# Squared deviations from the total instead of the negative mean, in a decoder layer with its engine orders chosen anew

**Trace summary.** One profiled execution on the slowest core, in us unless ns is written; L12 is line 12 of the kernel. 1 busy time (PEld: TensorE's weight loads), 2 busy tenths in 40 slices (PEclk: granted clock), 3 DMA queues, 4 the chain that ended last, 5 costly groups with the idle time before them and its releaser, 6 DMA issues.

```text
span 150.8 us, 4766 instructions
## 1 busy us (share of the span) xinstructions
PE 134.4 (89%) x1737; PEld 91.3 (61%) x1737; DVE 132.4 (88%) x421; ACT 115.8 (77%) x319; POOL 100.6 (67%) x212
## 2 busy tenths in 40 slices
PE   6999999999997999999999989998998988996440
PEld 1955747465763547775685756775676766664230
DVE  0228999999988899998999999999999999999972
ACT  3245656767894587979998999979999899978940
POOL 4020262518854657758889789799989899998542
PEclk9999999999999999999999999999999999999997
DMA  4889944150279305542283137856576962102222
GB/s 145 242 266 325 286 166 110 38 137 2 56 204 208 99 0 152 151 137 58 58 238 91 35 63 152 261 127 179 120 236 108 125 172 57 35 4 70 76 71 70
DMA packets 24713, 19.33 MB, mean 128 GB/s; under 512 B 13169, under 2 KB 20209, under 8 KB 24689
## 3 DMA queue, kind: packets, MB, share of 16 engines
q1 hardware_dynamic: 24400, 18.76, 47.3%
q10 hardware_dynamic: 288, 0.26, 0.5%
HBM read 14.16 MB, written 2.10 MB: 108 GB/s over the span
## 4 chain that ended last, share of the span: by engine, by line
PE 50%; DVE 18%; POOL 13%; ACT 9%; issue 6%; DMA 2%; POOLq 0%
PE banks L839 11%; DVE x L2131 7%; PE banks L886 6%; PE banks L859 6%; PE banks L893 6%; POOL probs L419 5%; ACT probs L1486 4%; PE banks L845 4%; PE banks L913 4%; POOL rstd L413 4%; PE banks L876 3%; PE banks L900 3%; POOL ve L408 2%; PE banks L869 2%; PE banks L800 2%
## 5 line engine op out<-in xcount | busy, mean ns | idle before, releaser
L419 POOL TENSOR_SCALAR_AFFINE_SELECT probs<-probs 128x512 f32<-128x512 f32 x64 | 41.1, 661 | 8.0 <-ACT probs L1486 7.4
L2131 DVE TENSOR_REDUCE x<-banks 128x4 f32<-128x512 f32 x64 | 41.7, 679 | 2.2 <-PE banks L869 2.1
L1486 ACT ACTIVATE probs<-banks 128x512 f32<-128x512 f32 x64 | 34.9, 602 | 3.9 <-PE banks L886 3.6
L413 POOL TENSOR_TENSOR rstd<-ve,power 128x1 f32<-128x1 f32 x48 | 27.8, 583 | 2.8
L839 PE MATMUL banks<-w_in,xT_s 128*128 128x512 f32 x60 | 28.4, 601 | 0.0
L1504 ACT ACTIVATE dev<-r,neg 128x256 f32<-128x256 f32 x41 | 21.0, 515 | 2.4 <-DVE neg L2104 2.4
L893 PE MATMUL banks<-probs,vals 128*32 128x128 f32 x512 | 19.5, 278 | 0.7 <-ACT probs L1486 0.3
L886 PE MATMUL banks<-x1T,keys 32*128 32x128 f32 x512 | 18.8, 283 | 1.1 <-ACT yT_s L1474 0.4
L886 PEld LDWEIGHTS banks<-x1T,keys 32*128 32x128 f32 x512 | 15.7, 186 | 5.8 <-DVE x L2131 2.3
L408 POOL TENSOR_SCALAR ve<-spread 128x1 f32<-128x1 f32 x48 | 10.2, 213 | 13.1 <-ACT dev L1504 9.9
L859 PE MATMUL banks<-w_out,yT_s 128*128 128x256 f32 x64 | 17.1, 389 | 0.0
(11 more groups left out here) (87 smaller groups left out, 254.1 us busy)
## 6 DMA issues: line engine op xcount, KB each, us to landing
keys<-ctxK SPq DMA_DIRECT2D x16, 256.0 KB, 4.1
vals<-ctxV SPq DMA_DIRECT2D x16, 256.0 KB, 3.6
xT_s<-xT SPq DMA_DIRECT2D x16, 128.0 KB, 3.2
x_s<-x SPq DMA_DIRECT2D x16, 128.0 KB, 3.3
out<-res SPq DMA_DIRECT2D x16, 128.0 KB, 2.5
fv_s<-ffn_vT SPq DMA_DIRECT2D x1, 256.0 KB, 3.7
woT_s<-w_oT SPq DMA_DIRECT2D x1, 256.0 KB, 4.1
fw_s<-ffn_wT SPq DMA_DIRECT2D x1, 256.0 KB, 4.8
```

The lines of the kernel that those rows point to most:

```text
L413: nc.gpsimd.tensor_tensor(rstd[i][n % RING][:], ve[i][n % RING][:], power[:], ALU.pow).then_inc(rstd_done[i], 1)
L419: nc.gpsimd.affine_select(out=part, in_=part, compare_op=ALU.is_ge, fill=0.0, base=0, pattern=[[0, GH], [1, TOK]], channel_multiplier=-1). ...
L1486: nc.scalar.activation(probs[n % RING][:, c, :, :].rearrange("p g q -> p (g q)"), p[SCORES[n][c]][:], ACT.Exp, scale=HD ** -0.5).then_inc( ...
L2131: nc.vector.tensor_reduce(x1[n % X1R][:, c::GH, HD], p[APPROX[n][c]][:].rearrange("p (h k) -> p h k", h=GH), AX.X, ALU.max, negate=True).t ...
```

**Timings so far.**

- median of 3 runs: 151.88 us (151.87 to 153.0)
- profiled execution, first to last instruction: 150.8 us; no other time of this execution is recorded
- TensorE busy: 134.4 us (89%)
- VectorE busy: 132.4 us (88%), 421 instructions
- ScalarE busy: 115.8 us (77%), 319 instructions
- GpSimd busy: 100.6 us (67%), 212 instructions
- chain that ended last, by engine: PE 50%; DVE 18%; POOL 13%; ACT 9%; issue 6%; DMA 2%
- granted TensorE clock, mean: 0.995 of full speed

**Reference program.**

```python
def _layernorm(x, axis=-1, eps=1e-05):
    m = jnp.mean(x, axis=axis, keepdims=True)
    v = jnp.var(x, axis=axis, keepdims=True)
    return (x - m) / jnp.sqrt(v + eps)
...
    def _L0_attn_ref(x, W_q, W_kv, W_o):
        ...
        q = (x @ W_q.T).reshape(B, S, H, hd)
        kv = (x @ W_kv.T).reshape(B, S, H, hd)
        qf = jnp.fft.fft(q, axis=-1)
        kvf = jnp.fft.fft(kv, axis=-1)
        qf = _l2_normalize_complex(qf)
        kvf = _l2_normalize_complex(kvf)
        kvf = jnp.cumsum(kvf, axis=1)
        qv = qf * kvf
        values_hat = jnp.fft.ifft(qv, axis=-1).real.astype(x.dtype)
        return values_hat.reshape(B, S, D) @ W_o.T
...
    def _L0_ffn_ref(x, weight, rram_variation):
        ...
        x_q = ternary_quantize(x, TH_X, SC_X)
        w_q = ternary_quantize(weight, TH_W, SC_W)
        w_rram = w_q + rram_variation
        return jnp.einsum('bsd,od->bso', x_q, w_rram)
    x = _layernorm(x + _L0_attn_ref(x, L0_attn_W_q, L0_attn_W_kv, L0_attn_W_o), axis=-1)
    x = _layernorm(x + _L0_xattn_ref(x, ctx_2048, ctx_2048), axis=-1)
    x = _layernorm(x + _L0_ffn_ref(x, L0_ffn_weight, L0_ffn_rram_variation), axis=-1)
    return x
```

**Change tried.** The squared deviations are computed as (total - 256 r)^2 from the total itself, and the variance is scaled by 1/256^3 in place of 1/256. The negative mean, still needed for the normalisations, moves from VectorE to GpSimd. Residuals always lie in SBUF; the option to leave some of the second and third in PSUM is gone. The PSUM banks, the order of every engine's list and the order of the loads are other ones. The share of the operations that may run on either of two engines changes: VectorE takes five results, three first normalisations, one copy of the transposed output and one comparison more, and makes eight shifts less; ScalarE and GpSimd have as many less of these. Two more transposes of the quantised input go by DMA and two fewer by TensorE.

```diff
@@ tables
-IN_PSUM = ((0, 0, 0, 0, 0, 0, 0, 0, 0, 0, 0, 0, 0, 0, 0, 0),
-           (0, 0, 0, 0, 0, 0, 0, 0, 0, 0, 0, 0, 0, 1, 1, 1),
-           (0, 0, 0, 0, 0, 0, 0, 0, 0, 0, 1, 0, 1, 0, 1, 1))
...
         def residual(n, i):
-            if IN_PSUM[i][n]:
-                return pv(n)[:, :, 0:HD] if i == 1 else heads(p[(ATT, None, FFN)[i][n]][:, 0:DIM])
-            return heads((r1, r2, r3)[i][n % len((r1, r2, r3)[i])][:])
+            return heads((r1, r2, r3)[i][n % RING][:])
...
@@ SyncE, first loads
             sp.dma_start(first_s[:], kv_dft).then_inc(in_first, 16)
             load_xT(0)
+            load_x(2)
+            sp.dma_start(ident_s[:], ident).then_inc(in_ident, 16)
+            load_x(1)
             sp.dma_start(wq_s[1][:], w_q[1]).then_inc(in_q[1], 16)
+            load_x(5)
+            load_xT(3)
+            load_vals(4)
+            load_x(3)
             load_xT(1)
...
@@ GpSimd
-                nc.gpsimd.tensor_scalar(ve[i][n % RING][:], spread[i][n % RING][:], 1.0 / DIM, LN_EPS, ALU.mult,
+                nc.gpsimd.tensor_scalar(ve[i][n % RING][:], spread[i][n % RING][:], 1.0 / DIM ** 3, LN_EPS, ALU.mult,
                                         ALU.add).then_inc(ve_done[i], 1)
...
+            def negative_mean(n, i):
+
+                nc.gpsimd.tensor_scalar(neg[i][n % RING][:], total[i][n % RING][:], -1.0 / DIM, None, ALU.mult
+                                        ).then_inc(neg_done[i], 1)
...
+            pool.wait_ge(added[2], 15)
+            negative_mean(14, 2)
             pool.wait_ge(var[2], 15)
             variance(14, 2)
             pool.wait_ge(ve_done[2], 15)
             root(14, 2)
             pool.wait_ge(var[2], 16)
             variance(15, 2)
+            negative_mean(15, 2)
             pool.wait_ge(ve_done[2], 16)
             root(15, 2)
...
@@ ScalarE
-                nc.scalar.activation(heads(dev[i][n % RING][:]), residual(n, i), ACT.Square, bias=neg[i][n % RING][:],
-                                     accum_out=spread[i][n % RING][:]).then_inc(var[i], 1)
+                nc.scalar.activation(heads(dev[i][n % RING][:]), residual(n, i), ACT.Square, bias=total[i][n % RING][:],
+                                     scale=-float(DIM), accum_out=spread[i][n % RING][:]).then_inc(var[i], 1)
...
-            act.wait_ge(neg_done[2], 16)
+            act.wait_ge(added[2], 16)
             deviations(15, 2)
...
@@ VectorE
-            def negative_mean(n, i):
-
-                nc.vector.tensor_scalar(neg[i][n % RING][:], total[i][n % RING][:], -1.0 / DIM, None, ALU.mult).then_inc(neg_done[i], 1)
...
```

More of the change, by code:

```diff
@@ L190, in decoder_layer @@
[L190 to L193, removed]
+        in_first, in_kv, in_idft, in_wo, in_upto, in_ident = (
+            sem(n) for n in ("in_first", "in_kv", "in_idft", "in_wo", "in_upto", "in_ident"))
+        in_pairs, in_fw, in_fv, warm_ready, power_set, x1_clear = (
+            sem(n) for n in ("in_pairs", "in_fw", "in_fv", "warm_ready", "power_set", "x1_clear"))
@@ new lines, in decoder_layer @@
+        above_done_pool, xq_done, xqT, xqT_copied, ffn, out_ready = (
+            sem(n) for n in ("above_done_pool", "xq_done", "xqT", "xqT_copied", "ffn", "out_ready"))
+        out_ready_dve, mask_go = (
+            sem(n) for n in ("out_ready_dve", "mask_go"))
+        in_q, x1T_b_in, xqT_in, stored, folded_kv, folded_q = (
+            [sem(f"{n}{i}") for i in range(2)] for n in ("in_q", "x1T_b_in", "xqT_in", "stored", "folded_kv", "folded_q"))
+        w_kv_ready, w_q_ready = (
+            [sem(f"{n}{i}") for i in range(2)] for n in ("w_kv_ready", "w_q_ready"))
@@ L195, in decoder_layer @@
+        added, neg_done, var, ve_done, rstd_done, shift_done = (
+            [sem(f"{n}{i}") for i in range(3)] for n in ("added", "neg_done", "var", "ve_done", "rstd_done", "shift_done"))
+        maxed, exps, masked, pv_done = (
+            [sem(f"{n}{i}") for i in range(4)] for n in ("maxed", "exps", "masked", "pv_done"))
+        xT_in, x_in, keys_in, vals_in = (
+            [sem(f"{n}{i}") for i in range(6)] for n in ("xT_in", "x_in", "keys_in", "vals_in"))
         block = stack.enter_context(nc.Block())
@@ L308, in _ @@
+            load_x(15)
+            sp.wait_ge(out_ready_dve, 1)
+            store(0)
+            sp.wait_ge(scored, 5)
+            load_keys(10)
+            sp.wait_ge(x1_b_done, 9)
+            transpose_x1_b(7)
+            sp.wait_ge(out_ready_dve, 2)
+            store(1)
+            sp.wait_ge(approx, 7)
+            transpose_x1_b(8)
+            transpose_xq(2)
+            load_vals(9)
+            sp.wait_ge(pv_done[2], 5)
+            load_vals(10)
             sp.wait_ge(xq_done, 4)
@@ new lines, in _ @@
+            pool.wait_ge(var[0], 8)
+            variance(7, 0)
+            pool.wait_ge(added[0], 9)
+            negative_mean(8, 0)
+            pool.wait_ge(ve_done[0], 8)
+            root(7, 0)
+            pool.wait_ge(added[2], 1)
+            negative_mean(0, 2)
+            pool.wait_ge(straight, 11)
+            y_real(10)
+            pool.wait_ge(var[0], 9)
+            variance(8, 0)
+            pool.wait_ge(var[2], 1)
+            variance(0, 2)
+            pool.wait_ge(ve_done[0], 9)
@@ new lines, in _ @@
+            root(8, 0)
+            pool.wait_ge(ve_done[2], 1)
+            root(0, 2)
+            pool.wait_ge(added[2], 2)
+            negative_mean(1, 2)
+            y_imaginary(10)
+            pool.wait_ge(straight, 12)
+            y_real(11)
+            pool.wait_ge(y_cos, 12)
+            y_imaginary(11)
+            pool.wait_ge(added[1], 3)
+            negative_mean(2, 1)
+            pool.wait_ge(exps[3], 4)
+            mask(3, 3)
+            pool.wait_ge(exps[1], 4)
+            mask(3, 1)
@@ L574, in _ @@
             root(9, 0)
+            negative_mean(9, 0)
+            variance(1, 2)
+            pool.wait_ge(ve_done[2], 2)
+            root(1, 2)
+            pool.wait_ge(exps[1], 5)
+            mask(4, 1)
+            pool.wait_ge(exps[3], 5)
+            mask(4, 3)
+            pool.wait_ge(exps[0], 5)
+            mask(4, 0)
+            pool.wait_ge(exps[2], 5)
+            mask(4, 2)
+            pool.wait_ge(var[1], 4)
+            variance(3, 1)
+            negative_mean(3, 1)
+            pool.wait_ge(ve_done[1], 4)
@@ new lines, in _ @@
+            root(3, 1)
+            pool.wait_ge(x2_done, 4)
+            ternary_above(3)
+            pool.wait_ge(added[0], 11)
+            negative_mean(10, 0)
+            pool.wait_ge(var[0], 11)
+            variance(10, 0)
+            pool.wait_ge(added[2], 3)
+            negative_mean(2, 2)
+            pool.wait_ge(ve_done[0], 11)
+            root(10, 0)
+            pool.wait_ge(added[1], 5)
+            negative_mean(4, 1)
+            pool.wait_ge(var[1], 5)
+            variance(4, 1)
@@ new lines, in _ @@
+            pool.wait_ge(ve_done[1], 5)
+            root(4, 1)
+            pool.wait_ge(straight, 13)
+            y_real(12)
+            pool.wait_ge(var[2], 3)
+            variance(2, 2)
+            pool.wait_ge(y_cos, 13)
+            y_imaginary(12)
+            pool.wait_ge(ve_done[2], 3)
+            root(2, 2)
+            pool.wait_ge(exps[3], 6)
+            mask(5, 3)
+            pool.wait_ge(exps[1], 6)
+            mask(5, 1)
+            pool.wait_ge(exps[0], 6)
+            mask(5, 0)
@@ L613, in _ @@
             root(11, 0)
+            pool.wait_ge(var[2], 4)
+            variance(3, 2)
+            pool.wait_ge(ve_done[2], 4)
+            root(3, 2)
+            negative_mean(11, 0)
+            negative_mean(3, 2)
+            pool.wait_ge(added[2], 5)
+            negative_mean(4, 2)
+            pool.wait_ge(straight, 15)
+            y_real(14)
+            pool.wait_ge(exps[1], 7)
+            mask(6, 1)
+            pool.wait_ge(added[1], 6)
+            negative_mean(5, 1)
+            pool.wait_ge(exps[3], 7)
@@ new lines, in _ @@
+            mask(6, 3)
+            pool.wait_ge(exps[2], 7)
+            mask(6, 2)
+            pool.wait_ge(exps[0], 7)
+            mask(6, 0)
+            pool.wait_ge(added[0], 13)
+            negative_mean(12, 0)
+            pool.wait_ge(var[1], 6)
+            variance(5, 1)
+            pool.wait_ge(ve_done[1], 6)
+            root(5, 1)
+            pool.wait_ge(var[0], 13)
+            variance(12, 0)
+            pool.wait_ge(exps[2], 8)
+            mask(7, 2)
+            pool.wait_ge(exps[0], 8)
@@ L614, in _ @@
+            mask(7, 0)
+            pool.wait_ge(x2_done, 6)
+            ternary_above(5)
             pool.wait_ge(exps[1], 8)
             mask(7, 1)
-            pool.wait_ge(var[1], 6)
-            variance(5, 1)
+            pool.wait_ge(exps[3], 8)
             mask(7, 3)
-            pool.wait_ge(ve_done[1], 6)
-            root(5, 1)
-            mask(7, 0)
-            mask(7, 2)
-            pool.wait_ge(x2_done, 6)
-            ternary_above(5)
+            pool.wait_ge(var[2], 5)
```

(247 more changed lines are left out.)

2458 lines of the change are left out of this document (1084 added, 1374 removed).

**Forecast.** No single engine was taken to bound the long middle, with VectorE fullest. 151.9 - 2.5 (VectorE) + 0.6 (GpSimd) + 0.5 (start) = 150.5 us, less 0.7 for the shorter chain: 149.8 us, range 146.6 to 153.8.

**Effect.** Run time went up by 5.0%.

The changed kernel is slower: 159.67 us (median of 4 runs, 159.5 to 160.45) against 152.44 us for the kernel before (median of 4). The ratio is 1.050, 95% interval 1.044 to 1.057, some 7 us. Its profiled execution took 159.81 us, with a span of 158.1 us.

What follows compares the result with a forecast made beforehand.

Steps and rivals of the forecast that it cites:

- the charge for GpSimd: 48 negative means moved to GpSimd, 10 us of work at 0.21 us each, charged at 0.6 us of time.
- the new orders at nothing: New lists priced only as a gain, perhaps 0.7 us through the shorter chain; loads and late start charged 0.5 us.
- VectorE's gain: Over the whole kernel VectorE has 3.5 us less work, of which 2.5 us counted where it is full.
- The shorter chain: From sum to deviation in all 48 normalisations, usable by the new order: perhaps another 0.7 us faster.
- the late transfers: At the start, second xT block behind eight more transfers, late first x block and output weights: 0.5 us slower.
- nothing was left: At the end, deviations' 0.16 us saved wait is offset by the last negative mean on GpSimd, 0.2 us.
- the strongest way to the other side: GpSimd bounds from 100 us, about 20 negative means add 0.27 us each, start slips 1 us: about 154 us.

**Why the prediction was wrong.**

**The main cause.** The changed kernel lost some 7 us to two things, and each of them alone makes the kernel slower. The first is the move of 48 one-column operations, the negative means, to GpSimd, which has no room for them. With this move and the new form of the deviations alone, all lists as before, the kernel is 1.049 times as long as before (1.038 to 1.061), as much as with the whole change, 1.050. With 48 operations on GpSimd that nobody reads and everything else as before, it is 9.7 us longer, fastest run against fastest. The second is the rest of the change: the new lists, banks and loads, and the operations that change their engine with them. With the negative means taken back to VectorE, the changed kernel took 156.95 in place of 159.67 us and was still 1.028 times as long as the kernel before (1.019 to 1.038). So in the new lists the move costs 2.7 us, and the rest of the change some 4. The prices do not add: the move alone costs some 7.5 us in the old lists.

**The step that failed: the charge for GpSimd.** I moved 10 us of work there and charged 0.6 us, because GpSimd was idle for 50 us of the span. The 10 us were about right, as its busy time rose from 100.6 to 110.6 us. The charge was not, though I had seen that only 1.7 us of idle time lay between 120 and 140 us. Idle time of the whole span was the wrong measure. Most of it lay ahead of 60 us, where the masks had not come or were few; from 100 us on GpSimd was busy 18.4 and 18.3 of each 20 us, and everything behind it (masked probabilities, roots, normalisations) went through it. The window from 100 to 120 us of the kernel before (us, then busy us of TensorE, its weight loads, VectorE, ScalarE and GpSimd, clock, DMA share, GB/s):

```profile
100.00:120.00 20.00, 18.55 (x363) 14.12 (x360) 19.32 (x61) 18.29 (x49) 18.37 (x37) 1.00 0.75 162
```

With the move alone the kernel ran level with the old one until 75 us and fell behind from there. Its chain of waits went through GpSimd for 34% of the span in place of 13%.

A record of a mean on GpSimd lasts 0.26 us in the mean, and the next operation starts 0.31 us after it (median of 48 in the kernel with the move alone; 0.22 us in the changed kernel). On VectorE the record lasts 0.14 us, but the next operation starts 0.07 us after it. These are neighbours on VectorE in the kernel before, and on GpSimd in the kernel with the move alone (start us, us):

```profile
136.11 0.15 DVE L2104 TENSOR_SCALAR neg<-total 128x1 f32<-128x1 f32 x1
136.22 0.43 DVE L2141 TENSOR_TENSOR banks<-banks,rden 128x256 f32<-128x256 f32 x1
```

```profile
115.89 0.22 POOL L417 TENSOR_SCALAR neg<-total 128x1 f32<-128x1 f32 x1
116.19 0.19 POOL L408 TENSOR_SCALAR ve<-spread 128x1 f32<-128x1 f32 x1
```

By these medians I estimate that the operations took 48 x 0.07 = 3 us of VectorE and, in the old lists, 48 x 0.31 = 15 us of GpSimd. The Trainium skill, "GPSIMD Engine Reference", section 3.1, says that an instruction passes through two stages of software on GpSimd and one on VectorE; the spacing here, 0.31 against 0.07 us, goes that way, though no run here separates the stages.

**The step that failed: the new orders at nothing.** I counted 0.5 us for the loads and, for the new lists and banks, only a gain. With the negative means on VectorE the kernel was still some 4 us longer than before, and the first loads in the order of their use gave back only 0.8 us of this (156.14 in place of 156.95 us), which lies within the noise.

**VectorE's gain had the wrong sign.** I had VectorE's busy time 3.5 us lower, and 2.5 us of this in the time; it rose from 132.4 to 134.2 us. I counted 6.6 us for the means from the sum of their records. Records on VectorE overlap: with the move alone its busy time fell by 1.5 us, from 132.4 to 130.9, and in the new lists by 2.9. What the change adds to VectorE took more than that. So did two operations that became longer in the new lists, the ternary input (529 in place of 449 ns) and the second residual sum (503 in place of 463 ns); the last part below says why. VectorE also waited more: with the move alone its idle time up to its last operation rose from 16.2 to 25.1 us, much of it ahead of operations that want a root or a comparison from GpSimd. What VectorE would gain if the means went away and GpSimd got nothing was not run.

**The shorter chain was worth nothing.** I gave the deviations' earlier start 0.7 us. With the deviations from the total alone, in the old lists, the kernel took 1.003 of the time before (0.999 to 1.008). That the new order could use it was not tested by itself.

**The start was worse than charged.** I charged 0.5 us for the late transfers and named the second block of xT first; the first row maximum came 3.1 us late. For that block TensorE waited 0.30 us. What stood on the chain was the inverse table, whose transfer was issued only at 11.66 us, behind the loads put ahead of it; the product of the output weights with it started at 17.58 us, where it had started at 15.61 us. From the changed kernel (start us, us; the first line from its chain that ended last, the others from TensorE's list, with the idle time before them):

```profile
11.66 5.83 DMA idftT_s<-idftT
```

```profile
9.53 5.42 PE L955 MATMUL banks<-w_in,xT_s 128*128 128x512 f32 x12 [0.30 <-DMA xT_s<-xT]
...
17.58 1.10 PE L931 MATMUL banks<-woT_s,idftT_s 128*128 128x256 f32 x4 [0.48 <-DMA idftT_s<-idftT]
```

Of the 3.1 us, 0.8 went away with the means back on VectorE (30.0 in place of 30.8 us), and 1.4 more with the first loads in the order of their use, the blocks of xT, the inverse table and the output weights ahead (28.6 in place of 30.0 us). A delay made at the start reached the end in full: where VectorE had to stand still for 4.1 us for the feed-forward weights, the first row maxima were 3.2 us later and the last 3.7.

**What held.** At the end, nothing was left: from the start of the last feed-forward sum to the start of the last result it takes 2.27 us (153.20 to 155.47) after 2.41 (145.61 to 148.02). And the strongest way to the other side was right in part: GpSimd as the bound, with the means and their gaps adding to the time, and a late start. It was priced at 154 us, and it left out that the new lists cost time by themselves.

**What stays open.** With the means on VectorE and the first loads in the order of their use, the new lists still took 1.021 of the time before (1.013 to 1.030). Counted one after another, the row maxima of this kernel are 0.9 us ahead of those of the kernel before at 56 us and 2.6 us behind them at 90 us. TensorE is busy 6.34 of the 8 us from 72 to 80 there and was busy all 8 before, but one transpose issued earlier brought it to 7.12 us and did not change the time (155.81 us). VectorE is busy 137.1 us in this kernel, 4.7 more than in the kernel before, of which 2.3 us are the longer ternary inputs and second residual sums; that this is the loss is not shown, as no run tested it. Which of the new orders or banks makes the loss was not isolated.

**What to carry to other kernels.**

Before small work is moved to an engine with idle time, look at where in the span the idle time lies: on a chain that passes from engine to engine, an engine that is full in the last third has no room for more. Price a small operation by the distance to the next start on its engine, not by its record: here 0.07 us on VectorE and 0.31 on GpSimd in the old lists, so the move made an estimated 3 us into 15. Test a set of new lists without the move that came with it, as here the lists cost some 4 us of their own. And an order of loads is good only for the lists that it was made for: put under the new lists here, the old order cost 3 us.

**What the runs showed of the hardware.**

The variance and the mean, both tensor-scalar operations on one column, cost GpSimd nearly the same, 0.20 to 0.22 us and 0.25 to 0.26 us; so does a product nobody reads, 0.27 us. The root by power costs 0.58 us.

GpSimd and VectorE hold each other up. The Trainium skill, "SBUF — State Buffer", section "SBUF: two separate sides", says that a GpSimd operation that reads SBUF and a VectorE operation with two SBUF inputs shut each other out. The traces agree: of VectorE's operations with two SBUF inputs, most take 0.37 to 0.45 us, but those that start within a mask of GpSimd often last until about 0.27 us after its end, 0.87 us at the most. The residual sums that have one input in PSUM never exceed 0.47 us. A mask and a second residual sum of the changed kernel (start us, us):

```profile
92.21 0.65 POOL L421 TENSOR_SCALAR_AFFINE_SELECT probs<-probs 128x512 f32<-128x512 f32 x1
```

```profile
92.29 0.84 DVE L2180 SCALAR_TENSOR_TENSOR r<-att,x 128x256 f32<-128x256 f32 x1
```

The ternary input and the second residual sum in the kernel before, and in the changed one (busy us, mean ns | idle before):

```profile
L2126 DVE SCALAR_TENSOR_TENSOR xq<-x,above 128x256 bf16<-128x256 f32 x16 | 7.2, 449 | 0.1
...
L2092 DVE SCALAR_TENSOR_TENSOR r<-att,x 128x256 f32<-128x256 f32 x13 | 6.0, 463 | 0.1
```

```profile
L2210 DVE SCALAR_TENSOR_TENSOR xq<-x,above 128x256 bf16<-128x256 f32 x16 | 8.5, 529 | 0.5 <-POOL above L426 0.3
...
L2180 DVE SCALAR_TENSOR_TENSOR r<-att,x 128x256 f32<-128x256 f32 x16 | 8.1, 503 | 0.2
```

In the kernel before, 3 of these 29 operations last over 0.6 us, in the changed one 8 of 32, and with its means back on VectorE 9 of 32. So on VectorE it is the new lists that pay for this and not the move: with the move alone it is 2 of 29, with 470 and 431 ns on average. On GpSimd the move pays too: a mean that starts 0.04 us behind a ternary input takes 0.47 us, where the median is 0.23.

The granted clock of TensorE was 0.95 of full speed from 120 to 140 us with the move alone, where it had been 1.00. It was 0.54 from 138 to 140 us and 0.60 from 140 to 142, for most of that time the lower of its two levels, 1.2 in place of 2.4 GHz. It fell behind the stretch from 134 to 138 us, in which TensorE was busy only 2.2 of 4 us and waited 1.8 us for a mask of GpSimd; from 138 to 142 us it was busy all the time. So a stall on GpSimd can be paid for a second time, by an amount that no run here isolates.
